# Attention: the second product pair for the row maxima over all 128 rows

### What is the reference?

```python
def _L3_conv_ref(x, W_kv, b_kv):
    b, c, h, w = x.shape                     # after t = tokens of 64 x 64
    v = jnp.einsum('bchw,oc->bohw', x, W_kv) + b_kv[None, :, None, None]
    L = h * w
    values = v.reshape(b, c, L).transpose(0, 2, 1)
    queries = x.reshape(b, c, L).transpose(0, 2, 1)
    scores = jnp.einsum('blc,btc->blt', queries, values) / jnp.sqrt(jnp.asarray(c, x.dtype))
    attn = jax.nn.softmax(scores, axis=-1)
    out = jnp.einsum('blt,btv->blv', attn, values)
    return out.transpose(0, 2, 1).reshape(b, c, h, w)
```

### Which lines change?

The second pair of each two steps, which stands at the end of `two_steps` and so right ahead of the whole score products of the next two steps, takes all 128 rows for both of its products. Each then gives query high by key high plus key low. The first pair of the two steps and the pairs ahead of the loop stay over 64 rows.

```diff
@@ -1935,7 +1935,8 @@
-                def pair(out, m, j):
+                def pair(out, m, j, whole=False):
+
                     a, h = j // PAIR_KEYS, j % PAIR_KEYS
...
@@ -1943,9 +1944,10 @@
                     for e in range(2):
-                        keys = tiles_of(key[m // NCH % 2][own_half(e), 2 * h * BANK:(2 * h + 2) * BANK], e)
+                        rows = slice(0, P) if whole else own_half(e)
+                        keys = tiles_of(key[m // NCH % 2][rows, 2 * h * BANK:(2 * h + 2) * BANK], e)
                         at = m % NCH * CH + a * P
-                        mm = pe.matmul(out[:, e, :], query_hh[own_half(e), at:at + P], keys, start=True, stop=True)
+                        mm = pe.matmul(out[:, e, :], query_hh[rows, at:at + P], keys, start=True, stop=True)
                     return mm
...
@@ -1984,10 +1986,10 @@
-                def next_pair(m, u):
+                def next_pair(m, u, whole=False):
                     if u < pairs_in(m):
                         pe.wait_ge(piece_read, m * STEPS + (u + 1))
-                        pair(pieces, *pair_at(m, u)).then_inc(piece_ready, 1)
+                        pair(pieces, *pair_at(m, u), whole).then_inc(piece_ready, 1)
...
@@ -2028,7 +2030,8 @@
                     if m or u:
                         for r in range(2):
                             mix(m * STEPS + u - 2 + r)
-                    next_pair(m, u + 1)
+
+                    next_pair(m, u + 1, whole=True)
```

### What does the profiler show before the change?

One profiled execution on the slowest core, in us unless ns is written; L12 is line 12 of the kernel. 1 busy time (PEld: TensorE's weight loads), 2 busy tenths in 40 slices (PEclk: granted clock), 3 DMA queues, 4 the chain that ended last, 5 costly groups with the idle time before them and its releaser, 6 DMA issues. The chain is left out here.

```text
span 3622.7 us, 44729 instructions
## 1 busy us (share of the span) xinstructions
PE 3003.0 (83%) x16363; PEld 1961.7 (54%) x16363; DVE 2263.8 (62%) x3448; ACT 1212.4 (33%) x1767; POOL 1374.8 (38%) x1303
## 2 busy tenths in 40 slices
PE   5688888888888888877965574699999999999986
PEld 3377777777777777754544453244444444444444
DVE  4656666666666666667864765666666666666643
ACT  4011111111111111116533343555455455544443
POOL 2377777777777777737950201000000000000000
PEclk8888877878787787778977797699999999999998
DMA  4653333333333333310020020000000000000012
GB/s 123 142 142 105 105 104 105 105 105 104 105 104 105 105 104 105 105 57 1 0 55 8 1 55 4 0 1 1 1 1 1 1 1 1 1 1 1 1 24 79
DMA packets 147446, 196.04 MB, mean 54 GB/s; under 512 B 93540, under 2 KB 106822, under 8 KB 146823
## 3 DMA queue, kind: packets, MB, share of 16 engines
q0 software_dynamic: 55296, 151.07, 14.2%
q1 hardware_dynamic: 92039, 43.43, 5.1%
HBM read 172.90 MB, written 21.50 MB: 54 GB/s over the span
## 5 line engine op out<-in xcount | busy, mean ns | idle before, releaser
L699 POOL DMA_INDIRECT g_corners<-corner_table,g_index x1152 | 1092.9, 949 | 438.7 <-issue 350.6
L865 PE MATMUL g_turned<-ident,g_weighted 128*128 128x128 f32 (+1 forms) x5120 | 815.1, 332 | 150.0 <-DVE g_weighted L716 150.0
L865 PEld LDWEIGHTS g_turned<-ident,g_weighted 128*128 128x128 f32 (+1 forms) x5120 | 784.7, 236 | 215.6 <-DVE g_weighted L716 159.0
L2129 DVE TENSOR_REDUCE a_piece_max<-a_pieces 128x1 f32<-128x1024 f32 x492 | 602.1, 1224 | 359.3 <-PE a_pieces L1948 356.8
L2097 ACT ACTIVATE a_probs<-a_scores 128x1024 f32<-128x1024 f32 x512 | 503.3, 1020 | 581.1 <-PE a_scores L2024 580.5
L1980 PE MATMUL a_outs<-a_probs,a_value 128*64 128x512 f32 x2048 | 495.7, 605 | 0.0
L716 DVE TENSOR_TENSOR g_weighted<-g_corners,g_weight_now 128x2304 f32<-128x2304 f32 x128 | 326.9, 2554 | 109.4 <-DMA g_corners<-corner_table,g_index 98.5
L916 ACT ACTIVATE g_sample_t<-g_turned 128x512 f32<-128x512 f32 x128 | 76.4, 597 | 951.7 <-PE g_turned L865 951.7
L1934 POOL COPY a_value<-layer_normed 128x1008 f32<-128x1008 f32 x8 | 8.2, 1026 | 974.9 <-PE a_outs L1980 954.6
L2021 PE MATMUL a_scores<-a_query_hh,a_key 128*128 128x512 f32 x1024 | 318.0, 430 | 3.7 <-DVE a_query_hh L2140 1.9
L873 PE MATMUL g_product<-g_w_conv,g_sample_t 128*128 128x64 f32 (+1 forms) x1280 | 187.8, 284 | 107.6 <-ACT g_sample_t L918 107.6
(11 more groups left out here) (332 smaller groups left out, 3409.3 us busy)
## 6 DMA issues: line engine op xcount, KB each, us to landing
g_corners<-corner_table,g_index POOLq DMA_INDIRECT x1152, 2.7
corner_table<-deform_normed SPq DMA_DIRECT2D x256, 64.0 KB, 1.8
e_w<-in_L_ffn_weight_dram SPq DMA_DIRECT2D x3, 2080.0 KB
load_x<-in_x_dram SPq DMA_DIRECT2D x4, 1024.0 KB, 7.3
out_dram<-store_x SPq DMA_DIRECT2D x16, 256.0 KB, 2.0
e_sel<-in_sel_dram SPq DMA_DIRECT2D x3, 512.0 KB
w_proj<-in_proj_dram SPq DMA_DIRECT2D x1, 768.0 KB, 4.8
c_blocks<-in_conv_w_dram SPq DMA_DIRECT2D x1, 576.0 KB
```

Source lines behind the costliest of these rows:

```text
L699: pool.indirect_dma_start(corners[r][:, t].rearrange("p k c -> p (k c)"), None, rows[s], bass.IndirectOffsetOnAxis(ap=index_now[r][:, t:t ...
L865: mm = pe.matmul(turned[0:part, h * P:(h + 1) * P], weighted[s % 2][:, n, at], k.ident[:], start=(n == 0), stop=(n == 3))
L2129: dve.tensor_reduce(piece_max[:, a, h:h + 1], banks.rearrange("p e q -> p (e q)"), AX_X, ALU.max, negate=True).then_inc(done, 1)
```

### How fast was the old version?

| | before |
|---|---|
| runs, us | 3616.12, 3624.66, 8155.11 |
| median, us | 3624.66 |
| profiled execution: time / span, us | 3624.48 / 3622.7 |
| mean granted TensorE clock, whole span | 0.867 |
| granted clock from 2330 to 3470 us | 0.99 to 1.00 |
| TensorE matmul busy, 2800 to 3150 us | 345.48 of 350 us |
| VectorE busy, 2800 to 3150 us | 235.72 of 350 us |
| ScalarE busy, 2800 to 3150 us | 180.43 of 350 us |
| products of pairs on `pieces` | 984, from 2329.3 to 3472.8 us |
| reductions of pairs | 492, 1224 ns each |

### What was expected?

The prediction took TensorE to bound the loop. Its terms, 0 to +7 us (serial products) and 0 to +10 us (VectorE), were taken as +5 us on a median of 3624.66 us: 3630 us, range 3611 to 3647.

### What happened to the run time?

The edit hardly moved the run time (+0.44%).

The changed kernel takes 3635.86 us (median of nine runs, 3625.95 to 3642.47) against 3621.58 us for the kernel before: ratio 1.0044, 95% interval 1.0032 to 1.0057 (not exactly the quotient of the two medians). It is slower, by less than half a per cent. One execution of the kernel before, of 8155.11 us, is left out of the comparisons.

What follows compares the result with a forecast made beforehand.

Steps and rivals of the forecast that it cites:

- The two nearly cancel: Second pair to whole scores: two serial products, about 0.46 us, replace 0.43 us with its arrangement change; +0.03 us a turn at most.
- serial term: Second pair's products one behind the other, less the saved arrangement change: at most +0.03 us over 246 turns, 0 to +7 us.
- VectorE term: Later reduction after the second pair makes the next pair's weights load late: 0 to +0.04 us a turn, 0 to +10 us.
- part is hidden: Next pair's weight load, up to 0.09 us late, stands 0.55 us ahead of the mixing products, which hides part.
- The slower end: Whole 0.23 us of later reduction reaches TensorE in each of 246 turns: 57 us, 3681 us; slower by over 2% had chance 0.03.

### Why was the prediction right?

The forecast was 3630 us (3611 to 3647), slightly slower within 2%; 3635.86 us were measured, and 3628.48 us when both kernels were run again. The range holds both. The way (slower, by little) and the main step came true; one of the two terms of the sum was wrong, and that the figure came so near is partly luck.

**The main cause.** In each turn of two steps the second pair's two products run one behind the other instead of side by side, which costs one product of 512 columns, 0.23 us; one change of arrangement fewer gives about 0.20 us back. What is left, 0.033 us a turn on average over 246 turns, makes the attention's loop 1151.2 us long instead of 1143.1. With a shorter reduction on VectorE in both kernels, so that it has no part, the change costs the loop 8.7 us, 1146.0 against 1137.3.

**The two nearly cancel: right.** The prediction set 0.43 us, the time from the second pair to the whole scores before, against 0.46 us for two serial products. Both prices were then measured apart: a third product over all rows lengthened an undisturbed pair by 0.22 to 0.23 us; issuing the half-row products twice lengthened it by 0.23 us too, so those do run side by side, and the other 0.20 of the 0.43 us are put down to the change. With the first pair whole instead of the second, where whole rows add an arrangement rather than save one, the stretch between the neighbours grew by 0.43 us in the median turn, 0.23 for the product and 0.20 for the change; the loop grew by 92.7 us, 0.38 us a turn, as other gaps closed by 8.3 us, and the kernel took 3720.89 us. The Trainium skill, "TensorEngine Tiling (Array Packing)", section "Key Properties", says that a change of tiling mode makes TensorE drain, while tiles within one mode work independently. The traces agree: about 0.20 us for the change, and 0.23 us for two products side by side.

**The size of the serial term: a little low.** It was put at 0.03 us a turn at most, 0 to 7 us; it measured 8.1 to 8.7 us, 0.033 to 0.035 us a turn. The prediction took all 246 turns as alike, with the scores right behind the pair. In the 160 turns that are so, its bound holds: the pair took 22.7 us more in all and the scores gave 19.0 us back, 0.023 us a turn. The excess comes from turns with other products in between, above all the 30 with the transposes of the maxima, a third arrangement, where nothing was given back behind them (10.6 us from them to the scores in both kernels): 2.5 us, 0.083 us a turn. Even there the pair took only 0.14 us longer in the median turn, 0.57 against 0.43, and not the 0.23 us of a product that nothing pays for. So the price of a change is not the same between all neighbours; why is open.

**The VectorE term: wrong.** The prediction gave 0 to 0.04 us a turn, 0 to 10 us, for a later reduction that makes the next pair's weights late, part of it hidden. The lateness came: in a plain turn those weights waited 0.17 us for VectorE, until 0.05 us after the reduction's end at 2794.82, and loaded 0.11 us ahead of their products (2794.87 and 2794.98) instead of 0.23 (2787.72 and 2787.95). But that load stands ahead of products that still run, and the products themselves did not move: from the 64-row products to the first pair it is 0.57 us in both, to the mixing products 0.90 us with the change and 0.89 without, and over the loop the two gaps around the first pair hold 225.7 against 225.8 us. The step that failed was "part is hidden": all of it was. VectorE's waits do cost both kernels 5 to 6 us, in 24 turns that follow other work of VectorE, and the change left that as it was.

**What the figure hid.** The two terms, 0 to 7 and 0 to 10 us, have their middle at 8.5 us, but the forecast took 5, for which it names only that the lowest run lay 8 us under the median; and it added the 5 to 3624.66 us, the median of three runs, where nine gave 3621.58. The one error made the forecast lower by 3.5 us, the other higher by 3. The change alone measured 8.1 us in the loop and 14 and 9 us in the whole time. The rest of the 14 us was in no term. The two profiled executions of the first comparison lie 18.0 us apart: 8.1 in the loop, 4.4 ahead of it and 5.4 behind the attention, in code that the change doesn't touch. In the repeat the changed kernel reached its loop at 2322.1 us, earlier than the kernel before had (2329.8), and the time stood 9 us over. That is the luck in the figure: errors of about 3 us either way that cancelled. And the middles of the terms, 3.5 and 5 us, would have met the loop's 8.1 us only because a VectorE term that turned out to be zero stood in for the serial one.

**The slower end** (each turn takes on the full 0.23 us of a later reduction, 3681 us) did not come, for the same reason: the reduction's delay never reached TensorE's products.

### What carries over to other kernels?

Where TensorE is the limit, count for each order of work the products that stream one behind the other and the changes of arrangement (128 rows, 64 rows side by side, 64 columns side by side). Here a change was worth about 0.20 us and a product of 512 columns 0.23 us, so whole rows in place of two halves came out nearly even where they saved one change for the product added, and cost 0.43 us where they added one. Price the neighbours of every turn, not of the usual one: 30 turns of 246 carried 2.5 of the 8.1 us. A wait named in the profile is part of what a change costs only if removing it shortens the changed kernel by more than the kernel before. So make the same cut in both: a cut in the changed kernel alone can seem to bring back most of the loss. And look when the engine named in a wait had ended its work: here 198.8 us of listed waits for VectorE went on for half a microsecond after it had.

### What did the runs show of the hardware that was not expected?

The loop's length repeated to 0.01 us between two executions of the changed kernel (1151.17 us in both), while the whole time of ten runs of it ranged over 7.6 us. In both the granted clock rose to full speed 5.8 to 5.9 us after the loop's start and stayed there to its end; the variation came from the stages around it. Behind the attention TensorE's granted clock fell from 2.4 to 1.2 GHz a few microseconds after the attention's products had ended (in the kernel before at 3516.8 us, with the last mixing product ended at 3512.8), and rose and fell several times more; the stretches at either level came out differently from one execution to the next, and the same instructions took 107.6 us at a mean of 0.84 and 115.3 us at 0.76.

The weight loads of the 64-row first pair could come 0.12 us later against the products around them, and wait for VectorE 161 times instead of 37, without a product starting later: the loop's two gaps around that pair held 225.7 and 225.8 us.
